# A feature-interaction kernel: one gather batch per group, its row writes on ScalarE's queue, and x transposed out of the operand rows

**Trace summary.** The page is one execution under the profiler, slowest core; times in us unless marked ns, Lnnn a source line. Parts: engine busy times, 40 slices in busy tenths (PEclk is TensorE's granted clock), DMA queues, the critical chain, the costliest instruction groups (busy, mean ns, idle before and its releaser), DMA issues.

```text
span 520.0 us, 7082 instructions
## 1 busy us (share of the span) xinstructions
PE 418.3 (80%) x2304; PEld 223.2 (43%) x2304; DVE 291.2 (56%) x454; ACT 286.9 (55%) x915; POOL 316.8 (61%) x324
## 2 busy tenths in 40 slices
PE   0005293589797499799999998989999999999967
PEld 0001031234343155355555454545555656565546
DVE  3306516276674785667775756676667575666000
ACT  0002053438387277466676775766777566666652
POOL 4777777777777777777777777777777720000000
PEclk9999676879799699799999999999999999999989
DMA  8364754888876887888878868887788688850000
GB/s 234 73 172 115 207 143 120 221 237 218 220 232 177 244 262 189 232 242 232 257 214 229 237 196 224 245 242 242 204 217 257 172 252 250 230 183 1 1 1 0
DMA packets 41387, 99.12 MB, mean 191 GB/s; under 512 B 9979, under 2 KB 15589, under 8 KB 41222
## 3 DMA queue, kind: packets, MB, share of 16 engines
q1 hardware_dynamic: 29458, 89.85, 59.0%
q0 software_dynamic: 10240, 5.26, 6.8%
q10 hardware_dynamic: 1652, 3.56, 2.6%
HBM read 90.77 MB, written 7.87 MB: 190 GB/s over the span
## 4 chain that ended last, share of the span: by engine, by line
POOL 45%; PE 31%; issue 14%; DMA 5%; ACT 2%; SPq 1%; DVE 0%; ACTq 0%
POOL gath L177 45%; PE bank_H L361 14%; PE bank_C L361 10%; PE bank_G L361 5%; DMA xh<-xs_d 3%; DMA gath<-in_table,ids_sb 1%; PE bank_T L368 1%; ACT gq L260 1%; SPq L209 1%; PE bank_X L376 1%; DMA base_sb<-in_base 1%; ACT pq L260 1%; ACT top L260 0%; SPq L195 0%; SPq L199 0%
## 5 line engine op out<-in xcount | busy, mean ns | idle before, releaser
L237 DVE TENSOR_TENSOR z<-op 117x512 f32<-117x512 f32 x448 | 280.9, 695 | 179.9 <-DMA op<-xs_d 122.3
L177 POOL DMA_INDIRECT gath<-in_table,ids_sb x320 | 316.6, 989 | 102.2 <-issue 97.2
L361 PE MATMUL bank_H<-z,w1s 117*64 117x512 f32 x896 | 228.9, 642 | 0.0
L260 ACT ACTIVATE pq<-bank_G 64x240 f32<-64x240 f32 (+1 forms) x192 | 64.5, 336 | 68.2 <-PE bank_G L361 62.2
L361 PEld LDWEIGHTS bank_H<-z,w1s 117*64 117x64 f32 x896 | 59.1, 144 | 98.0 <-issue 77.0
L376 PE MATMUL bank_X<-ident_f,xh 78*128 78x78 f32 x128 | 16.8, 260 | 92.2 <-DMA xh<-xs_d 92.2
L361 PEld LDWEIGHTS bank_G<-xblk,hx 128*103 128x103 f32 x512 | 67.2, 168 | 52.5 <-issue 46.2
L361 PE MATMUL bank_G<-xblk,hx 128*103 128x156 f32 x512 | 83.6, 306 | 1.6 <-ACT gq L260 0.9
L260 ACT ACTIVATE gq<-bank_G 39x156 f32<-39x156 f32 (+5 forms) x288 | 80.3, 279 | 3.3
L260 ACT ACTIVATE xblk<-bank_X 32x156 f32<-32x156 f32 x256 | 74.3, 290 | 2.2
L260 ACT ACTIVATE hx<-bank_X 128x156 f32<-128x156 f32 x64 | 19.3, 302 | 80.6 <-PE bank_X L376 77.6
(11 more groups left out here) (19 smaller groups left out, 66.0 us busy)
## 6 DMA issues: line engine op xcount, KB each, us to landing
op<-xs_d SPq DMA_DIRECT2D x160, 468.0 KB
gath<-in_table,ids_sb POOLq DMA_INDIRECT x320
xh<-xs_d SPq DMA_DIRECT2D x32, 156.0 KB
xs_d<-gath SPq DMA_DIRECT2D x48, 80.0 KB
xs_d<-gath SPq DMA_DIRECT2D x56, 40.0 KB
w2f<-in_w ACTq DMA_DIRECT2D x1, 1280.0 KB, 9.7
wt_sb<-in_wt ACTq DMA_DIRECT2D x1, 512.0 KB, 11.6
xs_d<-gath SPq DMA_DIRECT2D x8, 64.0 KB
```

The costliest lines, as they stand in the source:

```text
L177: pool.indirect_dma_start(out=gath[:, b % NG, j, :], out_offset=None, in_=table, in_offset=bass.IndirectOffsetOnAxis(ap=ids_sb[:, j, b:b + ...
L237: nc.vector.tensor_tensor(z[:, n, cols], op[:, k % NO, a, cols], op[:, k % NO, b, cols], ALU.mult).then_inc(s_z, 1)
L260: return nc.scalar.activation(dst, src, ACT.Copy)
L361: return nc.tensor.matmul(dst, lhsT, rhs, start=first, stop=last)
```

**Old kernel.**

| what | before |
|---|---|
| median time, us | 519.37 |
| profiled execution, its own time / span, us | 521.81 / 520.0 |
| mean granted TensorE clock | 0.941 |
| TensorE matmul busy, us (share) | 418.3 (80%) |
| GpSimd busy, us (share) | 316.8 (61%) |
| VectorE busy, us (share) | 291.2 (56%) |
| ScalarE busy, us (share) | 286.9 (55%) |
| GpSimd's wait for the ids before its first gather, us | 5.0 |
| DMA, mean GB/s | 191 |

**Computes.**

```python
e = jnp.stack([tbl_0[ids[:, 0]], ..., tbl_38[ids[:, 38]]], axis=1)      # (1024, 39, 32)
conv1 = jnp.einsum('bid,bjd,ijk->bkd', x, x, W1)                        # x is e, K = 128
hidden1, final1 = conv1[:, :64, :], conv1[:, 64:, :]
conv2 = jnp.einsum('bid,bjd,ijk->bkd', x, hidden1, W2)
z = jnp.sum(jnp.concatenate([final1, conv2], axis=1), axis=2)
h = jnp.concatenate([z, dense_ctx], axis=1)
h = jnp.maximum(h @ W_top1 + b_top1, 0.0)
h = jnp.maximum(h @ W_top2 + b_top2, 0.0)
y = h @ W_top3
```

**Change tried.** Each group has its own ten gathers: a lane of 128 now holds ten consecutive (field, sample) rows, 1280 bytes, and one group is one buffer of `gath`. Four writes per group go to the scratch; those of groups 0 and 1 from SyncE's queue, those of group k+2 from ScalarE's, behind its copies of turn k. SyncE loads the five planes of group k as soon as its writes are in. The load `xh` is gone: TensorE transposes the rows of plane 0 (117, of which the first of three copies is used), in two halves of four transposes, through one bank; before it was four transposes of 78 rows.

```diff
+    LANES, REST = F * G // RUN, F * G % RUN * D
+    WHOLE = LANES // 16 * 16
+    AGAIN = -(-TURN * G // RUN // 16) * 16
...
+        def write_rows(engine, k):
+            engine.wait_ge(s_gath[k % NG], GATHER * (k // NG + 1))
+            lanes = xs_d[k, :, :].rearrange("f c -> (f c)").rearrange("(l c) -> l c", c=RUN * D)
+            rows = gath[:, k % NG, :, :].rearrange("p j d -> p (j d)")
+            for l0, l1 in [(0, WHOLE), (WHOLE, LANES)]:
+                engine.dma_start(lanes[l0:l1, :], rows[l0:l1, :]).then_inc(s_x[k % NX], 16)
+            engine.dma_start(lanes[LANES:LANES + 1, 0:REST], rows[LANES:LANES + 1, 0:REST]).then_inc(s_x[k % NX], 16)
+            again = bass.AP(xs_d.tensor, (k * XROWS + F) * COLS, [[RUN * D, AGAIN], [1, RUN * D]])
+            engine.dma_start(again, rows[0:AGAIN, :]).then_inc(s_x[k % NX], 16)
...
-            for b in range(NB):
-                if b >= NG:
-                    k = last_granule(b - NG)
-                    pool.wait_ge(s_x[k % NX], written(k))
+            for k in range(NK):
+                if k >= NG:
+                    pool.wait_ge(s_x[(k - NG) % NX], written(k - NG))
                 for j in range(RUN):
...
             for k in range(NK):
-                for b in range(batches_ahead(k - 1), batches_ahead(k)):
-                    write_units(b)
-
+                if k < 2:
+                    write_rows(sp, k)
                 sp.wait_ge(s_x[k % NX], written(k))
                 if k >= NO:
                     sp.wait_ge(s_z, 2 * NP * (k - NO + 1))
+                    sp.wait_ge(s_xt, 2 * (k - NO + 1))
                 for n, (first, step) in enumerate(SHIFTS):
                     sp.dma_start(op[:, k % NO, n, :], plane(k, first, step)).then_inc(s_op[k % NO][n], 16)
-                if k >= NO:
-                    sp.wait_ge(s_xt, k - NO + 1)
-                sp.dma_start(xh[:, k % NO, :], xs_d[k, 0:F, :].rearrange("f (h c) -> f h c", h=2)).then_inc(s_xh[k % NO], 16)
...
             for k in range(NK + 1):                      # ScalarE
                 if k > 0:
                     copy_hidden(k - 1)
                 if k < NK:
-                    place_x(k)
+                    place_x(k, 0)
                 if k > 0:
                     copy_hiddenT(k - 1)
+                if k < NK:
+                    place_x(k, 1)
+                if k > 0:
                     copy_pg(k - 1)
+                if k + 2 < NK:
+                    write_rows(act, k + 2)
                 behind(k)
...
-            def transpose_x(k):                          # TensorE
-                pe.wait_ge(s_xh[k % NO], 16 * (k // NO + 1))
-                if k > 0:
-                    pe.wait_ge(s_xc, k)
+            def transpose_x(k, h):
+                pe.wait_ge(s_op[k % NO][0], 16 * (k // NO + 1))
+                if k > 0 or h > 0:
+                    pe.wait_ge(s_xc, 2 * k + h)
                 for t in range(TH):
-                    last = nc.tensor.transpose(bank_X[:, t * XH:(t + 1) * XH], xh[:, k % NO, t * P:(t + 1) * P], ident_f[0:XH, 0:XH])
+                    col = h * HALF + t * P
+                    last = nc.tensor.transpose(bank_X[:, t * ROWS:(t + 1) * ROWS], op[:, k % NO, 0, col:col + P], ident_f[0:ROWS, 0:ROWS])
                 last.then_inc(s_xt, 1)
...
                 if k < NK:
-                    transpose_x(k)
                     if k == 0:
                         pe.wait_ge(s_const, 1)
-                    main(k, (0, 1, 2))
+                    main(k, (0,))
+                    transpose_x(k, 0)
+                    main(k, (1, 2))
                 if k > 0:
                     transpose_hidden(k - 1)
                 if k < NK:
+                    transpose_x(k, 1)
                     main(k, (3, 4))
```

More of the change, by code:

```diff
@@ L33, in build @@
     TILES = 2 * TH
[L34 to L37, removed]
+    RUN = ids.shape[2]
     PL = len(SHIFTS)
-    XH = 2 * F
     HXW = HID + F
@@ L45, in build @@
     TURN = max(first + (BLOCKS - 1) * step for first, step in SHIFTS)
-    XROWS = TURN + F
+    XROWS = F + TURN + 5
     RING = 16
@@ L52, in build @@
     NG, NX, NO = 4, 4, 2
[L54 to L77, removed]
-    for b in range(NB):
-        for k, _, row0, row1, _ in unit_runs(b):
-            again0, again1 = rewritten(row0, row1)
-            WRITES[k] += 1 + (again0 < again1)
+    LANES, REST = F * G // RUN, F * G % RUN * D
+    WHOLE = LANES // 16 * 16
+    AGAIN = -(-TURN * G // RUN // 16) * 16
+    GATHER, WRITE = 16 * RUN, 16 * 4
     def written(k):
-        return 16 * sum(WRITES[k % NX:k + 1:NX])
+        return WRITE * (k // NX + 1)
     xs_d = nc.dram_tensor("xs_d", (NK, XROWS, COLS), FP32, kind="Internal").ap()
@@ L97, in sem @@
             return ctx.enter_context(nc.semaphore(name))
-        ids_sb = sb("ids_sb", [P, RUN, NB], I32)
-        base_sb = sb("base_sb", [P, NB], I32)
+        ids_sb = sb("ids_sb", [P, NK, RUN], I32)
+        base_sb = sb("base_sb", [P, RUN], I32)
         ident_f = sb("ident_f", [P, P])
@@ L115, in build @@
         op = sb("op", [ROWS, NO, PL, COLS])
-        xh = sb("xh", [XH, NO, HALF])
         z = sb("z", [ROWS, NP, COLS])
@@ L149, in build @@
         s_op = [[sem(f"s_op{n}_{i}") for i in range(PL)] for n in range(NO)]
-        s_xh = [sem(f"s_xh{n}") for n in range(NO)]
         s_z = sem("s_z")
@@ L171, in _ @@
             pool.wait_ge(s_idx, 1)
-            for b in range(NB):
-                if b >= NG:
-                    k = last_granule(b - NG)
-                    pool.wait_ge(s_x[k % NX], written(k))
+            for k in range(NK):
+                if k >= NG:
+                    pool.wait_ge(s_x[(k - NG) % NX], written(k - NG))
                 for j in range(RUN):
                     pool.indirect_dma_start(
-                        out=gath[:, b % NG, j, :], out_offset=None, in_=table,
-                        in_offset=bass.IndirectOffsetOnAxis(ap=ids_sb[:, j, b:b + 1], axis=0)).then_inc(s_gath[b % NG], 16)
+                        out=gath[:, k % NG, j, :], out_offset=None, in_=table,
+                        in_offset=bass.IndirectOffsetOnAxis(ap=ids_sb[:, k, j:j + 1], axis=0)).then_inc(s_gath[k % NG], 16)
         @block.sync
@@ L220, in _ @@
             dve.wait_ge(s_ids, 32)
-            nc.vector.tensor_tensor(ids_sb[:, :, :], ids_sb[:, :, :], base_sb[:, :].unsqueeze(1).to_broadcast([P, RUN, NB]),
+            nc.vector.tensor_tensor(ids_sb[:, :, :], ids_sb[:, :, :], base_sb[:, :].unsqueeze(1).to_broadcast([P, NK, RUN]),
                                     ALU.add).then_inc(s_idx, 1)
@@ L273, in copy_hiddenT, with place_x @@
                      bank_T[:, :].rearrange("p (t g c) -> p t g c", t=TH, g=2)).then_inc(s_hT, 1)
-            def place_x(k):
-                act.wait_ge(s_xt, k + 1)
+            def place_x(k, h):
+                act.wait_ge(s_xt, 2 * k + h + 1)
                 if k == 0:
@@ L280, in place_x @@
                     act.wait_ge(s_pg, NF * (k - 1))
[L281 to L287, removed]
+                src = bank_X[:, 0:TH * ROWS].rearrange("p (t f b) -> p t f b", t=TH, b=BLOCKS)
+                tiles = slice(h * TH, (h + 1) * TH)
+                copy(hx[:, k % 2, tiles, HID:HXW], src[:, :, :, 0])
+                for g in range(G4):
+                    part = slice(g * D, (g + 1) * D)
+                    last = copy(xblk[part, k % 2, tiles, g, :], src[part, :, :, 0])
                 last.then_inc(s_xc, 1)
@@ L382, in gram @@
                     pe.wait_ge(s_hT, k + 1)
-                    pe.wait_ge(s_xc, k + 1)
+                    pe.wait_ge(s_xc, 2 * (k + 1))
                 if NF * k + j >= 2:
@@ L536 @@
     rows = BLOCKS * fields
-    run, lanes = 16, 128
-    padded_fields = 40
+    granule, lanes = 32, 128
     padded = np.concatenate([w1[:, :hidden], np.zeros((1, hidden), w1.dtype)])
@@ L559 @@
     starts = np.cumsum([0] + [t.shape[0] for t in tables])
-    field_of = np.arange(padded_fields) % fields
-    idx = ids[:, field_of].reshape(batch // run, run, padded_fields).transpose(0, 2, 1).reshape(-1, lanes, run).transpose(1, 2, 0)
-    base = np.tile(starts[field_of], batch // run).reshape(-1, lanes).T
+    flat = np.arange((fields + 1) * granule).reshape(lanes, -1)
+    field, sample = (flat // granule) % fields, flat % granule
+    idx = ids.reshape(-1, granule, fields)[:, sample, field].transpose(1, 0, 2)
+    base = starts[field]
     arrays = {
```

**Forecast.** Up to 180 us TensorE starves because loads queue behind the next batch's writes on SyncE; afterwards TensorE limits. 130 + 340 + 20 = 490 us, plus 5 us for stalls, gives 495 us, range 479 to 511.

**Outcome.** Change in run time: +1.8%.

The changed kernel takes 531.19 us (median of 4 runs, 526.83 to 538.60) against 520.37 us for the kernel before in the same comparison: ratio 1.0181, 95% interval 1.0101 to 1.0260. A repeat on another chip gave 530.17 against 520.78 us, ratio 1.0218 (1.0151 to 1.0285). It is slower by about 2%.

A forecast was written before the change was run, and what follows sets the result against it.

The forecast's parts named there:

- I add 5 us for stalls: ScalarE now issues four writes a turn and waits for gathers; group k+2's loads start behind its copies: 5 us.
- 130 us until group 8 is ready: Next batch out of the loads' way on SyncE: group 8 ready at about 130 us, 50 us sooner.
- 340 us for the rest as before: After 180 us TensorE is the limit, 77.26 of 80 us busy, and 340 us remain to the end.
- 20 us for wider transposes: On TensorE, eight transposes of 117 rows take 1.3 us instead of 0.49; 0.8 us for each of 24 groups.
- the way to the other side: Copies, writes, loads, product chain, two turns per loop, adds 1.5 us a turn: about 526 us; slower by over 0.5%: 0.10.
- 9 us from a group's last gather to its first matmul: Landing, write, first planes and product after a group's gathers: about 9 us before the group is ready.
- as forecast (121.1): On GpSimd, group k's gathers end at 5 + 12.9 (k + 1) us, ten gathers taking 12.9 us.
- GpSimd is not the reason: Up to 180 us TensorE starves, but not through gathers: GpSimd has 13 groups gathered by 180 us, TensorE does about eight.
- the gain that the prediction counted on: Taking the next batch out of the loads' way makes the kernel faster by over 0.5%, chance 0.83; 495 us predicted.

**Why the prediction was wrong.**

The prediction was 495 us, from 479 to 511; the kernel takes 531 us.

**Main cause.** The plane loads of group k+2 may start only when that group's rows have landed in the scratch, and ScalarE issues those writes last in turn k (a turn is one group's round on TensorE and ScalarE). From there write, landing, loads, products, TensorE's turn and ScalarE's copies form a loop of two turns: in the traced loop 1.1 us of copies and issue, 6.4 us of landing, 1.7 us for two load issues, 8.5 us until the third plane is in, 2.5 us to the third product, 8.3 us of TensorE, 28.5 us in all and 14.25 us a turn; from group 8 to group 31 the mean was 14.70 us. With the write alone issued 4.8 us earlier in the same turn the kernel took 503.2 us where it takes 530.2 unedited, with a turn of 13.89 us; with it one group further ahead at the same place in the turn, 516.6 us and 13.95 us; with the writes back on SyncE's queue, a group ahead of the loads, 510.7 us and 13.90 us. Three ways of giving the write more lead, nearly one turn length. What is left there is in the main TensorE, 237.7 of 240 us busy with the earlier write, and up to 200 us the gathers for which ScalarE waits ahead of that write. From group 24 on the loop no longer counts: seven turns take 104.01 us with the earlier write and without it.

**The step that failed: "I add 5 us for stalls".** The prediction summed 130 us until group 8 is ready, 340 us for the rest as before, 20 us for wider transposes, and 5 us for stalls because ScalarE now issues the writes. These stalls are the loop: moving the write alone took 27 us off (530.2 against 503.2), or 21 us between the two profiles, 3.5 us until group 8's transposes of x (150.4 against 147.0 us) and 17.7 us behind them (374.4 against 356.7 us to the end, where 340 + 20 = 360 were forecast). The loop was named, and even priced at 1.5 us a turn and 526 us, but as the way to the other side with 0.10, and its parts were not summed. That 526 lies close to the 530 measured is in part luck: the loop lengthened a turn by 0.8 us (14.70 against 13.89) and not 1.5, and group 8 was 20 us late, which that price did not hold.

**A second term too small: landing beside loads.** The prediction allowed 9 us from a group's last gather to its first matmul, for landing, write, first planes and product, and so had group 8 at 130 us; it gave no row for the 9 us, and no run shows them. In the kernel with the earlier write, where ScalarE already waits for the gathers, group 8's last gather ends at 122.1 us as forecast (121.1), and its first matmul starts 23.8 us later; for group 0 it is 17.6 and 30.86 us, 13.3 us. So about 15 of the 20 us by which group 8 is late belong to this term, which the place of the write does not cure. The write of group 0 and the loads behind it, then those of group 8 (start us, duration us):

```profile
18.99 0.83 SPq L145 DMA_DIRECT2D xs_d<-gath  x2
...
21.86 4.55 SPq L178 DMA_DIRECT2D op<-xs_d  x5
...
127.97 0.76 ACTq L145 DMA_DIRECT2D xs_d<-gath  x2
...
136.29 4.09 SPq L178 DMA_DIRECT2D op<-xs_d  x5
...
145.94 1.08 PE L331 MATMUL bank_H<-z,w1s 117*64 117x512 f32 x4 [2.95 <-DVE z L203]
```

The gathers' landing takes 1.4 us for group 0 and 5.9 for group 8, the write until the loads behind it are issued 2.9 and 8.3 us, the loads and the first product 9.0 and 9.7 us. Group 0 goes out with no plane load in flight. It went out from SyncE's queue and the later write from ScalarE's; but on ScalarE's own queue, too, the write of group 2, issued as the plane loads run out, took 3.7 us in the unedited kernel, where that of the traced loop, with loads in flight, took 7.5 us (207.34 to 214.84 us):

```profile
49.31 1.11 ACTq L145 DMA_DIRECT2D xs_d<-gath  x2
...
53.05 1.61 SPq L178 DMA_DIRECT2D op<-xs_d  x2
```

That the loads in flight are what delays the write is read from the traces; no run varied them alone. The Trainium skill, in "DMA: Bandwidth & Descriptors", section "Issuing engines are not separate DMA queues", says that transfers run on the same 16 DMA engines and interleave, whichever engine issued them. The trace agrees: from 210 to 214 us ScalarE's write (q10) moves beside the loads (q1); DMA queues from 210 to 211 us, packets, MB and share:

```profile
q1 hardware_dynamic: 60, 0.24, 77.9%
q10 hardware_dynamic: 39, 0.04, 12.3%
```

**The transposes of x.** They were given 0.8 us a turn, 20 us in all, and that term held. A turn in which TensorE never idles, with the same ten matmuls of layer 2, first before the change and then with the earlier write (start and end, length, PE busy):

```profile
187.62:199.59 11.97, 11.97 (x65) 6.50 (x64) 9.43 (x17) 10.35 (x34) 9.22 (x10) 1.00 0.68 201
173.98:186.76 12.78, 12.78 (x68) 6.80 (x66) 7.25 (x12) 8.33 (x27) 9.72 (x11) 1.00 0.72 205
```

That is 0.81 us more, and the last seven turns, from group 24 to 31, take 104.01 us against 98.41, 0.80 us more each. Over all 23 turns the two kernels differ by only 0.5 us a turn (13.89 against 13.38), since the kernel before itself waited for loads in some of them. The width is the smaller part: with 39 columns transposed instead of 117 such a turn is 12.57 us, and the kernel took 532.1 us without and 502.5 us with the earlier write (503.2 at full width). So the width of the transposes is not why the changed kernel is slower than predicted. Eight transposes instead of four were not tried alone.

**What held.** Before, the loads of group k stood behind the writes of group k+1's batch and so behind its gathers, and with that gone group 8 comes at 150.4 instead of 175.8 us. The order of the queue is the smaller part of this gain, though: with the writes back on SyncE's queue, each ahead of the loads of the group before, group 8 still came at 153.0 us. There those loads wait for ten gathers that end at 133.7 us; before, they waited for the batch of 16 that completes group 9, whose last gather ended at 149.0 us. So about 15 of the 25 us come with giving each group its own gathers. Gathers kept their 1.29 us each, but "GpSimd is not the reason" goes too far: in the chain of waits of the kernel before they stand up to 300 us (shares of the span).

```profile
POOL 45%; PE 31%; issue 14%; DMA 5%; ACT 2%; SPq 1%; DVE 0%; ACTq 0%
```

With the write early enough, the kernel at 503.2 us lies 3.8% below the one before (ratio 0.9623, interval 0.9552 to 0.9693), within the range predicted. So the gain that the prediction counted on was there. In the changed kernel 25 us are won up to group 8 and 30 lost after it: 18.7 of these against the kernel with the earlier write, by the loop, and 11.8 that remain with the earlier write, the transposes less what the kernel before lost in waits.

**What to carry to other kernels.**

When an issue moves into another engine's stream, its place in that stream becomes a dependence: write down the loop it closes (copies, landing, loads, product, matmuls), divide by the turns of lead, and compare with the busiest engine's turn before summing anything else. Take landing times from a stretch in which the DMA engines are loaded: 13.3 us from last gather to first matmul at the start were 23.8 us in the loaded stretch. Where the loop is longer than the turn, a few microseconds of earlier issue, or one group more of lead, cure it; but a wait placed in a busy engine's stream costs that engine at the start, where the data is not there yet (20.96 us of idle ScalarE with one group more).

**What the runs showed of the hardware.**

A transpose of 117 rows and one of 39 rows differ little on TensorE: the median record was 263 and 229 ns for a third of the columns, and a turn with eight of them and no idle time was 12.78 and 12.57 us. A write of 256 KB in four issues was 2.9 us from its first issue to the issue of the loads behind it with no plane loads in flight, 3.7 us as they ran out, and 7.5 us with them. Between the end of that last write and the first bytes of the next loads the DMA share was 0.07 for two microseconds.
